# Narrow-head attention: the first four heads' queries and keys loaded within the projection stage, constant rows set first

## The diff under test

In `qkv`, SyncE issues the first quad's seven loads after the stores of the second batch's first chunk, and waits for them at the phase's end. The loop over the two batches on SyncE is written out, so that store addresses are constants. GpSimd sets the first buffers' constant rows ahead of all else in all three stages; before, a0 did so behind its squares. In `attention`, SyncE no longer loads the first quad; it raises the semaphore by the same count.

```diff
+QUAD_LOADS = 7
+def quad_rows(Q, K, q_scr, k_scr, i, dh):
+    mrow = 3 * dh
+    for part, row in ((0, 0), (1, dh), (0, 2 * dh)):
+        yield f(Q[row:row + dh, :, :]), q_scr[part, i:i + 1].rearrange("o h p n -> p (o h) n")
+    yield f(Q[mrow:mrow + 2, :, :]), f(Q[ROWS - 2:ROWS, :, :])
+    for part, row in ((0, 0), (0, dh), (1, 2 * dh)):
+        yield f(K[row:row + dh, :, :]), k_scr[part, i:i + 1].rearrange("o h p n -> p (o h) n")
...
-                with sp.Fori(0, B) as b:
-                    for u in range(2):
-                        for m in range(nm):
...
+                def fetch(i):
+                    Q, K = first
+                    for m in (0, 2):
+                        sp.wait_ge(stored[m], 32 + 32 * 2)
+                    sp.wait_ge(first_set, 2)
+                    for dst, src in quad_rows(Q, K, q_scr, k_scr, i, dh):
+                        sp.dma_start(dst, src).then_inc(fetched, 16)
+
+                for u in range(2):
+                    for m in range(nm):
+                        store(0, u, m)
+                for u in range(2):
+                    for m in range(nm):
+                        store(1, u, m)
+                    if u == 0:
+                        fetch(0)
                 for m in range(nm):
                     sp.wait_ge(stored[m], 32 + 32 * NCH)
+                sp.wait_ge(fetched, 16 * QUAD_LOADS)

             @block.gpsimd
             def _(pool):
-                if not rms:
-                    set_constant_rows(pool, first, first_set)
+                set_constant_rows(pool, first, first_set)
                 if rms:
...
-                    set_constant_rows(pool, first, first_set)
...
-                load((0, 0))
-
+                sp.sem_inc(qk_in[0], loads_per_quad)
                 sp.wait_ge(rows_set, 2)
                 load((0, 1))
                 maxima((0, 0))
```

More of the change, by code:

```diff
@@ L437, in qkv @@
         pv = ph.psum("pv", [P, 2, CH])
-        vectors_in, first_set = ph.sem("vectors_in"), ph.sem("first_set")
+        vectors_in, first_set, fetched = ph.sem("vectors_in"), ph.sem("first_set"), ph.sem("fetched")
         projected, biased, squared, summed, logged, inverted, headed, cut_hi, cut_lo = (
@@ L460, in _, with store @@
                     sp.sem_inc(stored[m], 32)
-                with sp.Fori(0, B) as b:
-                    for u in range(2):
-                        for m in range(nm):
[L464 to L477, removed]
+                def store(b, u, m):
+                    sp.wait_ge(cut_lo, PER * b + (PER + u * nm + m + 1))
+                    for part, t in enumerate((qhi, qlo)):
+                        cs = slice(u * CH, (u + 1) * CH)
+                        if m < 2:
+                            dst = q_scr[part, quads * b + qg * m:quads * b + qg * (m + 1), :, :, cs]
+                        elif k_rows == P:
+                            dst = k_scr[part, quads * b + qg * (m - 2):quads * b + qg * (m - 1), :, :, cs]
+                        else:
+                            dst = k_scr[part, quads * b:quads * (b + 1), :, :, cs]
+                        rows = P if m < 2 else k_rows
+                        sp.dma_start(dst.rearrange("g h p n -> (g h p) n"), f(t[0:rows, m, :])).then_inc(stored[m], 16)
@@ L729, in attention @@
         ot_ready, ox_full, recd, o_free = (ph.sem(n) for n in ("ot_ready", "ox_full", "recd", "o_free"))
-        loads_per_quad = 16 * 7
+        loads_per_quad = 16 * QUAD_LOADS
         def number(q):
@@ L788, in load @@
                     u, i = ring(q), number(q)
[L789 to L796, removed]
+                    for dst, src in quad_rows(Q[u], K[u], q_scr, k_scr, i, dh):
+                        sp.dma_start(dst, src).then_inc(qk_in[u], 16)
                 def maxima(q):
```

## The computation

```python
# a0: 16 heads of 16, RMS norm on each head's q and k, no mask
q = (_rms(x, g_q) @ Wq + bq).reshape(B, T, H, d).transpose(0, 2, 1, 3)
scores = jnp.einsum('bhqd,bhkd->bhqk', _rms(q, g_head), _rms(k, g_head)) * scale
attn = jax.nn.softmax(scores, axis=-1)
...
# a1: 16 heads of 16, causal;  b1: 32 query heads of 8 on 8 key heads, causal
scores = jnp.where(causal, scores, jnp.float32(-jnp.inf))
A = jax.nn.softmax(scores, axis=-1)
```

## Baseline

| | |
|---|---|
| time, median of 3 runs | 2704.78 us (2703.87 to 2712.9) |
| the profiled execution: its time, its span | 2711.21 us, 2709.5 us |
| TensorE busy | 2297.4 us, 85% |
| VectorE busy | 1692.0 us, 62% |
| ScalarE busy | 1310.6 us, 48% |
| GpSimd busy | 387.2 us, 14% |
| mean granted TensorE clock, as a share of 2.4 GHz | 0.90 |
| loads of one quad in a 16-wide stage | six of 256 KB, one of 32 KB |

### Its profile

The page is one execution under the profiler, slowest core; times in us unless marked ns, Lnnn a source line. Parts: engine busy times, 40 slices in busy tenths (PEclk is TensorE's granted clock), DMA queues, the critical chain, the costliest instruction groups (busy, mean ns, idle before and its releaser), DMA issues. The chain is left out here.

```text
span 2709.5 us, 40540 instructions
## 1 busy us (share of the span) xinstructions
PE 2297.4 (85%) x13236; PEld 1546.3 (57%) x13236; DVE 1692.0 (62%) x4568; ACT 1310.6 (48%) x2682; POOL 387.2 (14%) x420
## 2 busy tenths in 40 slices
PE   3779999996793896693599998897799999999798
PEld 2535555545682775593555555786455555555587
DVE  4578888816455444555477773656677777774555
ACT  2506666665452333363226665323166666666322
POOL 2220000014423103333300001301100000000300
PEclk7759999998895997896769999898599999999799
DMA  2344122003441003252633310101210011100100
GB/s 80 119 74 118 25 38 36 1 3 88 136 135 50 1 0 80 74 172 78 158 41 49 50 26 14 36 0 49 63 17 15 15 16 17 18 18 2 47 1 31
DMA packets 102565, 134.91 MB, mean 50 GB/s; under 512 B 23928, under 2 KB 78712, under 8 KB 102168
## 3 DMA queue, kind: packets, MB, share of 16 engines
q1 hardware_dynamic: 96232, 115.74, 18.7%
q0 software_dynamic: 6144, 16.79, 1.9%
HBM read 84.77 MB, written 51.64 MB: 50 GB/s over the span
## 5 line engine op out<-in xcount | busy, mean ns | idle before, releaser
L969 ACT ACTIVATE a_at_PR<-a_at_s 128x512 f32<-128x512 f32 (+3 forms) x896 | 444.5, 552 | 285.2 <-PE a_at_s L881 218.9
L994 DVE TENSOR_REDUCE a_at_mxp<-a_at_s 128x1 f32<-128x512 f32 x640 | 405.8, 683 | 91.5 <-PE a_at_s L866 90.1
L969 ACT ACTIVATE b_at_PR<-b_at_s 128x512 f32<-128x512 f32 (+3 forms) x768 | 352.1, 492 | 189.2 <-PE b_at_s L885 127.4
L991 DVE CUSTOM_DVE_ANT_0 b_at_junk<-b_at_s,b_at_mask 128x128 bf16<-128x128 f32 (+3 forms) x512 | 241.7, 486 | 88.7 <-PE b_at_s L866 85.3
L866 PE MATMUL a_at_s<-a_at_K,a_at_Q 96*128 96x512 f32 (+1 forms) x560 | 233.6, 435 | 1.2 <-DVE a_at_mxp L991 0.9
L900 PE MATMUL a_at_o<-a_at_PR,a_at_VS 128*32 128x512 f32 (+3 forms) x1792 | 218.9, 561 | 0.0
L881 PE MATMUL a_at_s<-a_at_Q,a_at_K 96*128 96x512 f32 (+2 forms) x560 | 210.7, 394 | 3.9 <-ACT a_at_PR L969 3.5
L994 DVE TENSOR_REDUCE b_at_mxp<-b_at_s 128x1 f32<-128x512 f32 x256 | 176.2, 688 | 49.4 <-PE b_at_s L866 47.4
L866 PE MATMUL a_at_s<-a_K,a_Q 96*128 96x512 f32 (+1 forms) x336 | 153.3, 518 | 43.8 <-DMA a_K<-k 42.5
L866 PE MATMUL b_at_s<-b_at_K,b_at_Q 96*128 96x512 f32 (+1 forms) x480 | 187.4, 421 | 2.6 <-DVE b_at_mxp L991 2.3
L866 PEld LDWEIGHTS a_at_s<-a_at_K,a_at_Q 96*128 96x128 f32 x560 | 109.4, 199 | 115.1 <-DVE a_at_mxp L994 67.5
(11 more groups left out here) (354 smaller groups left out, 5132.8 us busy)
## 6 DMA issues: line engine op xcount, KB each, us to landing
m_xb<-xs SPq DMA_DIRECT2D x92, 128.0 KB, 2.3
ys<-m_ysb SPq DMA_DIRECT2D x92, 128.0 KB, 1.8
a_at_Q<-q SPq DMA_DIRECT2D x30, 256.0 KB
a_at_K<-k SPq DMA_DIRECT2D x30, 256.0 KB
xs<-in_moe_w SPq DMA_DIRECT2D x8, 720.0 KB
a_Q<-q SPq DMA_DIRECT2D x18, 256.0 KB
a_K<-k SPq DMA_DIRECT2D x18, 256.0 KB
m_stage<-in_moe_w SPq DMA_DIRECT2D x36, 128.0 KB, 2.3
```

Source lines behind the costliest of these rows:

```text
L969: act.activation(PR[:, n % 4, h, q0:CH], s2[:, bank2(q, n, h), q0:CH], ACT.Exp, scale=scale).then_inc(p_ready, 1)
L991: dve.tensor_tensor_reduce(junk[:, bank, 0:cols], s1[:, bank, 0:cols], mask[:, CH - cols:CH], 1.0, NEG, ALU.add, ALU.max, to).then_inc(s1_ ...
L994: dve.tensor_reduce(to, s1[:, bank, 0:cols], AX.X, ALU.max).then_inc(s1_free, 1)
```

## Forecast, written ahead of the run

The prediction took TensorE's wait for the first quad's loads, and the stores queued behind them, as the limit where the change acts. Gains of 6 + 8 + 7 = 21 us gave 2684 us, range 2668 to 2695 us.

## Measured

Faster: a run takes 0.57% less time than it did.

The changed kernel takes 2692.4 us (median of 6 runs, 2685.76 to 2699.02) against 2704.91 us for the kernel before in the same comparison. The ratio is 0.9943, 95% interval 0.9929 to 0.9957: 15.4 us faster by the ratio, 12.5 us by the medians.

The account below looks back on a forecast made before the run.

Parts of the forecast that it names:

- That only part of the wait goes: Start of attention in the first 16-wide stage: gain about 6 us of the 16, not all of it.
- The two other stages: Second 16-wide stage: 8 us gain, same traffic, ends later in TensorE's own work; 8-wide stage: 7 us.
- a third of the bytes for a third of the time: 8-wide stage: loads a third as much, so most of its 11.2 us wait should go, 7 us.
- Loads keep the DMA engines full: End of the projection stage: loads fill the engines at 125 GB/s, about 12.8 us; eight stores at 382 GB/s, 5.5 us.
- Behind the first matmul nothing new waits, so the gain stays: Attention after its first matmul: no new waits, so the 21 us gain from the three stages stays.
- The constant rows ahead of a0's squares: One stage's squares delayed some 1.5 us; GpSimd makes it up before the matmul that needs all of them.
- The rival for a slower kernel: Loads and stores slow each other, each stage ends about 3 us later than attention began before: 2714 us; slower 0.03.

## Afterwards

### Why the prediction was right in its direction and range, and its gain too high by a third or more

**The cause.** The kernel is faster, by 15.4 us by the ratio where 21 us were forecast, because TensorE waits 15.6 us less, in sum, between the last projection and the first score of the three narrow-head stages (a0 and a1 with heads of 16, b1 with heads of 8): 24.3, 18.2 and 11.2 us became 19.1, 12.8 and 6.2. The first four heads' loads start before the stage's last stores instead of after the barrier, and so run in part in time that the DMA engines had spare. Between 126 and 138 us, while the last stores of a0 ran, the DMA engines of the kernel before were busy for 0.41 to 0.67 of the time (the second figure from the end; the last is GB/s):

```profile
126.00:130.00 4.00, 3.23 (x12) 2.64 (x12) 3.86 (x8) 0.00 (x0) 0.00 (x0) 0.50 0.67 259
130.00:134.00 4.00, 0.00 (x0) 0.00 (x0) 3.86 (x8) 0.00 (x0) 0.00 (x0) 0.50 0.62 240
134.00:138.00 4.00, 0.00 (x0) 0.00 (x0) 0.26 (x1) 0.00 (x0) 0.05 (x1) 0.50 0.41 156
```

With the loads alone put back to the start of attention, the written-out loop and the early constant rows kept, the kernel took 2707.97 us beside 2708.84 before (ratio 0.9995), so nothing else in the change has a part that shows.

**That only part of the wait goes** was forecast, and was so. With the first loads left out altogether the three waits are 8.4, 1.5 and 1.3 us (2666.8 us, ratio 0.9845): 42.7 of 53.7 us hung on the loads, and the change takes 15.6. The other 27 us stay because the loads and, behind them on the same queue, the last stores are still under way when the projections are done. The forecast had the loads from issue plus 1.5 us at 125 GB/s, the last eight stores behind them, and the first score about 22 us after the loads' first issue (126.4 to 148 us). Measured in a0: 22.3 us (123.19 to 145.51 us). The loads are issued 11.5 us sooner there, measured from the last projection matmul, and the way from their issue to the first score is 6.2 us longer than the 16.1 us before. The gain, forecast at 6 us, is 5.2.

**The two other stages were mis-sized: 8 and 7 us forecast, 5.4 and 5.1 measured.** For the second stage with heads of 16, a1, the forecast gave 2 us more than for a0 because TensorE's own projections end later there. That was no term of the sum. Its traffic is a0's, the DMA engines set the stage's end in both, and the first score comes 22.4 us after the loads' first issue (1316.31 to 1338.71 us), as in a0. For the stage with heads of 8, b1, the forecast took a third of the bytes for a third of the time. The trace of the kernel before had the rate, and the forecast did not look it up; a window of its loads in b1 (the last two figures are the DMA busy share and GB/s):

```profile
1910.00:1914.00 4.00, 0.00 (x0) 0.00 (x0) 0.00 (x0) 0.00 (x0) 4.00 (x5) 0.50 0.51 64
```

Loads onto 8 partitions ran at 64 GB/s there, half of the 125 GB/s onto 16 in a0, so a third of the bytes takes about two thirds of the time. From the loads' issue to the first score b1 takes 13.8 us, against 10.2 before; that the rate of the loads is what made the gain 5.1 and not 7 is argued, no run tried it. The Trainium skill's page "SBUF — State Buffer", in "Door 1: The DMA port swizzle", says that a transfer's rate goes by how many of 16 ports its partitions reach, and gives 104 GB/s for the first 16 partitions. This case's loads onto 16 partitions, 115 to 141 GB/s, are above that figure, and the measurement decides; half the rate onto 8 goes with the rule. No run here isolates the port: the busy share, 0.51 in the row above against 1.03 for the loads of a0, would fit as well if only half of the DMA engines had work.

**"Loads keep the DMA engines full" was the wrong reading of a right number.** The sum came out because one queue served loads and stores in order, not because nothing more could move. With the loads on ScalarE's queue the busy share stayed at 1.0 while 255 to 292 GB/s moved instead of 115 to 141, the three waits fell by 9.8 us more, and the kernel took 2682.49 us (ratio 0.9907).

**"Behind the first matmul nothing new waits, so the gain stays"** held. The time followed the waits: 15.6 us less wait and 15.4 us less time here, 25.4 and 25.2 with the loads on ScalarE's queue, 42.7 and 42.0 without the first loads (times by the ratios). Only with the loads issued ahead of all stores of the second batch it did not, 42.3 us less wait and 27.6 less time, and what is missing there was lost ahead of the first score, within the projections (11.6 us more than without the loads). In the profiled pair alone it looks otherwise: a1 takes 313.9 us from its first score to the output projection's first matmul before, and 316.2 after (a0 takes 0.9 us less, b1 1.0 more). In a1 it is the granted clock. Windows at 40 to 50 and 50 to 60 us behind the first score, of the kernel before, of the changed one, and of the one with the loads put back (TensorE's busy time and matmuls second, the granted clock third from the end):

```profile
1394.40:1404.40 10.00, 10.00 (x46) 5.19 (x46) 5.19 (x18) 5.14 (x12) 0.00 (x0) 0.68 0.28 33
1404.40:1414.40 10.00, 10.00 (x67) 5.37 (x69) 7.50 (x24) 6.50 (x14) 0.00 (x0) 1.00 0.00 0
```

```profile
1378.70:1388.70 10.00, 10.00 (x38) 5.18 (x40) 4.61 (x14) 4.85 (x11) 0.00 (x0) 0.50 0.35 42
1388.70:1398.70 10.00, 10.00 (x65) 5.24 (x57) 6.53 (x21) 5.33 (x13) 0.00 (x0) 0.89 0.00 0
```

```profile
1394.60:1404.60 10.00, 10.00 (x41) 5.18 (x40) 4.57 (x14) 4.72 (x11) 0.00 (x0) 0.50 0.31 36
1404.60:1414.60 10.00, 10.00 (x65) 5.15 (x57) 6.74 (x21) 5.41 (x12) 0.00 (x0) 0.92 0.00 0
```

TensorE is busy throughout all of these windows. Before, it is back at the full 2.4 GHz (1.00) for all of the second window; after, it is still at 1.2 GHz (0.50) through the first and gets through 38 matmuls there instead of 46. But the shorter wait is not the reason. The kernel with the loads put back waits 18.4 us in a1, as before, and has the same late clock and 315.9 us; the kernels with the loads on ScalarE's queue and without the first loads wait 8.8 and 1.5 us and take 313.7 and 313.6. No run shows what decides when the clock comes back.

The spans of the profiled pair differ by 19.2 us, more than the waits explain: in the changed kernel's trace the three stages' projections, first to last matmul, were 4.2 us shorter (143.4 us against 147.6) and a0 began 1.7 us sooner. Whether the change has a part in that length stays open: with the loads put back it was 147.3 us, without the first loads 145.5, with the loads on ScalarE's queue 143.1, one trace each.

**The constant rows ahead of a0's squares** cost what was forecast. In the profiled pair GpSimd's first square starts 2.2 us after ScalarE began its first output instead of 0.9, 1.3 us later. The first matmul that takes squares starts 14.6 us after the first projection matmul, against 14.5 before: nothing is left of it.

**The rival for a slower kernel**, stores and loads that slow each other past the old start of attention, did not come about; each stage's first score came earlier.

### What to carry to other kernels

A load that moves across a barrier saves only the time in which it runs beside work that was there anyway; on one queue, what stands behind it moves to the stage's end, so add up the bytes from its issue to the barrier at the rate that the trace shows for each kind. Put such loads on another queue than the stores that buffers wait for: here that alone was worth about 10 us more (ratio 0.9907 instead of 0.9943), while an earlier place on the same queue emptied the wait at the barrier and lost 11.6 us within two of the stages, where stores held up the cuts and the clock fell. Take a rate from transfers with the same number of partitions, not from the bytes.

### What the runs showed of the hardware that was not expected

- A DMA busy share of 1.0 does not mean that no more bytes fit: loads onto 16 partitions filled it at 115 to 141 GB/s, and with stores on a second queue 255 to 292 GB/s moved at the same share. The Trainium skill's page "DMA: Bandwidth & Descriptors", in "Issuing engines are not separate DMA queues", says that starting DMAs from several engines saves only the starter's time. Here it shortened three waits by 9.8 us, and in a0 a last store that was issued no sooner landed 3.3 us sooner; the measurement decides.
- How long TensorE stays at 1.2 GHz behind the same wait differed from trace to trace: in a1, 40 to 50 and 50 to 60 us behind the first score, the granted clock was 0.68 and 1.00 after a wait of 18.2 us in the kernel before, and 0.50 and 0.92 after 18.4 us with the loads put back. So a difference of 2 us behind that wait, in one pair of traces, need not come from the change.
